# A gated delta rule's block inverse: where the first level is spread to block-diagonal form

## The chip, the cores and the metric

The kernel runs on one core of a Trainium2 chip. The metric is device time in microseconds (us) for one launch, from its first to its last instruction. A core has five engines with queues of their own: TensorE (PE in the profile, with its weight loads as PEld), VectorE (DVE), ScalarE (ACT), GpSimd (POOL) and SyncE (SP), which issues the DMAs. Each engine works through its queue in order, and the queues are held together by semaphores only.

## The reference, cut to what matters

Two transformer layers are computed on a (2, 1024, 256) input: a gated delta rule with 32 value heads and a mixture of experts, then grouped attention and a second mixture. The change lies in the delta rule. In the reference it goes by chunks of 64 tokens:

```python
M = jnp.where(strict, bc[..., :, None] * jnp.exp(diff) * jnp.einsum('nbhtd,nbhsd->nbhts', kc, kc), 0.0)
A = jnp.where(incl, scale * jnp.exp(diff) * jnp.einsum('nbhtd,nbhsd->nbhts', qc, kc), 0.0)
Tinv = jax.scipy.linalg.solve_triangular(I + M, jnp.broadcast_to(I, M.shape), lower=True)
u0 = jnp.einsum('nbhts,nbhsd->nbhtd', Tinv, bc[..., None] * vc)
w = jnp.einsum('nbhts,nbhsd->nbhtd', Tinv, (bc * jnp.exp(G))[..., None] * kc)
# scan over chunks: u = u0 - w S;  o = A u + qd S;  S = exp(gC) S + kd^T u
```

What matters is `Tinv`, the inverse of a unit lower triangular matrix, needed for each head and chunk before the state `S` can move on.

## The kernel before, in words

The kernel takes chunks of 128 tokens. `delta_phase` runs 128 steps, one for each of 16 key heads times 8 chunks; a step covers both batch rows and both value heads of the key head, so four 128x128 matrices (`M = 4` in the code) at once. The steps are pipelined by hand: `body(i, p, live)` on each engine mixes work of step i with work of steps i-1 and i-2, in an order written out line by line. Two steps (p = 0 and p = 1) make one turn of the hardware loop `turns`; where the text says odd and even steps, it means these two.

The inverse of each matrix is grown in levels. Blocks of 2 rows are inverted first, then 4, 8, 16 and 32 (the compact levels 1 to 4, `COMPACT`), then 64 and 128 (pair and half). The compact levels keep the four 32x32 diagonal blocks of all four heads in one 128x128 tile: `r_first` for the first one, `r_cmp` after it. One level goes round three engines:

- `turn_blocks` (L622): PE transposes the compact inverse into `bank[6]`, and `blocks_t` (L1062) copies it to `t_cmp` on DVE.
- `level_block` (L631): PE multiplies `m_cmp` by `r_blk`, the same inverse spread to block-diagonal form (four heads of 128 columns). `join_block` (L1067) puts the product into `z_neg` with a masked copy on DVE.
- `grow_block` (L641): PE multiplies `z_neg` by `t_cmp`; `grown_compact` (L884) and `grown_blocks` (L891) on ACT copy the result out as the next `r_cmp` and `r_blk`.

For the first level, DVE makes `r_first` itself: `first_level` transposes `m_cmp` (L1055) and copies its first sub-diagonal by a mask (L1057). `expand_first` (L878) then spreads `r_first` to `r_blk` on ACT, with four copies of 32 rows each, between `turned_half` (L905) and `grown_half` (L911).

Around that place, the order on DVE is: `first_level`, one tap of the convolution (`conv_ops(4)`, L1011), `copy_half` (`z_half`, L1082), `gates_silu` (L1126), `blocks_t(0)` (L1062), two taps (L1011), `join_block(1)` (L1067), one tap. On PE it is: `turn_blocks(0)` (L622), `grow_half` of the step before (L686, needs `z_half`), `level_block(1)` (L631, needs `t_cmp` and `r_blk`), `updates` of the step before (L696), `grow_block(1)` (L641, needs `z_neg`). On ACT, after `grown_half`, come `update_ends` (L925), `update_rows` (L918), `grown_compact(1)`, `grown_blocks(1)` and `output_rows` (L940), for which `project_output` (L736) on PE waits.

An instruction can carry one wait itself. Where the code asks for more, the others stand ahead of it in the queue as waiting-only instructions; the wait that the code names first is the one that the instruction carries.

Of the kernel before, what the change touches and what calls it, by code (L numbers as in the profile page):

```python
# [14 lines left out]
P = 128  # L15
# [9 lines left out]
SB = 32  # L25
# [326 lines left out]
def delta_phase(nc, A, sh, sem):  # L352

    with ExitStack() as ctx:
        def sb(name, shape, dt=F32):
# [76 lines left out]

        (dve_conv, dve_sq, dve_sv, dve_kqk, dve_m, dve_a, dve_n, dve_r0, dve_z, dve_t, dve_zp, dve_zh, dve_rhs, dve_qs, dve_s,
         dve_o, dve_zs, dve_y, dve_init) = (
            sem("dve_" + n) for n in ("conv", "sq", "sv", "kqk", "m", "a", "n", "r0", "z", "t", "zp", "zh", "rhs", "qs", "s",
                                      "o", "zs", "y", "init"))
# [97 lines left out]
        def _(pe):  # L534
# [9 lines left out]
            def project_a(i, p):  # L544

                need(pe, dve_rhs, i)
                if isinstance(i, int) and i == 0:
                    pe.wait_ge(act_ra, 2)
                project(pair(i, p), 2 * p, pe_pa)

            def project_b(i, p):

                need(pe, dve_qs, i)
                if isinstance(i, int) and i == 0:
                    pe.wait_ge(act_rb, 2)
                project(pair(i, p), 2 * p + 1, pe_pb)
# [4 lines left out]
            def keys_tokens(n, pn):  # L561

                pe.wait_ge(dve_sq, n + 1)
                need(pe, dve_s, n - 1)
                for a, side in enumerate((kt, qt)):
                    for b in range(B):
                        mm = pe.transpose(bank[4][:, (a * B + b) * P:(a * B + b + 1) * P], side(pn, b), ident)
                mm.then_inc(pe_kt, 1)

            def keys_keys(n, pn):  # L570

                need(pe, dve_o, n - 1)
                for b in range(B):
                    mm = pe.matmul(bank[5][:, b * 256:(b + 1) * 256], kt(pn, b), qkv[pn][:, 0:2, b, :], start=True, stop=True)
                mm.then_inc(pe_kqk, 1)

            def keys_state(n, pn):

                need(pe, dve_s, n)
                need(pe, act_ra, n + 3, STEPS)  # L580
                for b in range(B):
                    mm = pe.matmul(bank[0][:, b * 256:(b + 1) * 256], kt(pn, b), state[:, b].rearrange("p r e -> p (r e)"),
                                   start=True, stop=True)
                mm.then_inc(pe_ks, 1)

            def queries_state(n, pn):

                need(pe, act_rb, n + 3, STEPS)
                for b in range(B):
                    mm = pe.matmul(bank[1][:, b * 256:(b + 1) * 256], qt(pn, b), state[:, b].rearrange("p r e -> p (r e)"),  # L590
                                   start=True, stop=True)
                mm.then_inc(pe_qs, 1)

            def project_z(n, pn, b):

                if b == 0:
                    pe.wait_ge(ld_wz, 16 * (n // CH + 1))
                    pe.wait_ge(ld_h[pn], 16 * (n // 2 + 1))
                    need(pe, act_xt, n - 2)
                for k in range(KT):  # L600
                    mm = pe.matmul(bank[2][:, b * 256:(b + 1) * 256], h_in[pn][:, k, b, :], w_z[:, k, :],  # L601
                                   start=(k == 0), stop=(k == KT - 1))
                if b == B - 1:
                    mm.then_inc(pe_z, 1)

            def turn_v(n, pn):

                pe.wait_ge(dve_sv, n + 1)
                need(pe, dve_y, n)
                for m in range(M):  # L610
                    mm = pe.transpose(bank[3][:, cols(m)], qkv[pn][:, 2 + m % RATIO, m // RATIO, :], ident)
                mm.then_inc(pe_v, 1)

            def turn_blocks(l, n):

                if l == 0:
                    pe.wait_ge(dve_r0, n + 1)
                    need(pe, dve_t, TURNS * n)
                else:
                    pe.wait_ge(act_rc, GROWN * n + l)  # L620
                    pe.wait_ge(dve_z, GROWN * n + l)
# [12 lines left out]
            def grow_block(l, n):  # L634

                pe.wait_ge(dve_t, TURNS * n + l)
                pe.wait_ge(dve_z, GROWN * n + l)
                if l == 1:
                    need(pe, act_rh, n)
                for b in range(NB):  # L640
                    mm = pe.matmul(bank[7][SB * b:SB * (b + 1), 0:P], t_cmp[:, SB * b:SB * (b + 1)],  # L641
                                   z_neg[l][:, b * P:(b + 1) * P], start=True, stop=True)
                mm.then_inc(pe_inv, 1)

            def level_pair(n, pn):

                pe.wait_ge(act_rx, TURNS * (n + 1))
                need(pe, act_k, n + 2, STEPS)
                need(pe, act_sq, n + 2, STEPS)
                pe.sem_inc(sh.apart, 1)  # L650
# [39 lines left out]
            def updates(n):  # L690

                pe.wait_ge(dve_rhs, n + 1)
                pe.wait_ge(act_rh, n + 1)
                pe.wait_ge(act_vb, n + 1)
                for m in range(M):
# [3 lines left out]
            def state_update(n, pn):  # L699

                pe.wait_ge(act_ue, n + 1)
                for b in range(B):
# [4 lines left out]
            def attend(n, pn):  # L707

                pe.wait_ge(act_u, n + 1)
                pe.wait_ge(dve_a, n + 1)  # L710
                need(pe, dve_kqk, n + 2, STEPS)
                for m in range(M):
# [12 lines left out]
            def project_output(n, b):  # L725

                kh = n // CH
                if b == 0:
                    pe.wait_ge(act_xt, n + 1)
                    need(pe, act_u, n + 2, STEPS)  # L730
                    need(pe, act_ue, n + 2, STEPS)
                    if isinstance(n, int) and n == STEPS - 1:
# [17 lines left out]
            def body(i, p, live):  # L750
# [3 lines left out]
                if live(0):  # L754
                    keys_tokens(i, p)
                if live(1):
                    level_block(3, i - 1)
# [3 lines left out]
                    turn_blocks(3, i - 1)  # L761
                    turn_v(i - 1, q)
                    level_block(4, i - 1)
                if live(0):
# [34 lines left out]
                if live(1):  # L799
                    attend(i - 1, q)  # L800
                if live(0):
                    level_block(2, i)
                if live(2):
# [8 lines left out]
        def _(act):  # L812
# [28 lines left out]
            def square_sums(n):  # L841

                need(act, pl_rn, 2 * n - 1)
                for a, side in enumerate((1, 0)):
# [105 lines left out]
            def body(i, p, live):  # L950
# [25 lines left out]
                if live(1):  # L976
                    turned_half(i - 1)
                if live(0):
                    expand_first(i)
                if live(1):  # L980
                    grown_half(i - 1)
# [15 lines left out]
        def _(dve):  # L997
# [54 lines left out]
            def first_level(n):  # L1052
# [100 lines left out]
            def body(i, p, live):  # L1153
# [1121 lines left out]
```

## Time and profile before

| what | us |
|---|---|
| median of 3 runs | 4702.55 (4696.61 to 4703.56) |
| the profiled execution, own time | 4702.82 |
| its span, first to last instruction | 4701.0 |
| steady part of the delta stage looked at | 300 to 2900 |
| in these 2600 us: PE busy | 2454.74 |
| DVE busy | 2126.24 |
| ACT busy | 2116.46 |

The delta stage runs from about 100 to 2990 us. In its steady part PE is busy for 94% of the time, and DVE and ACT for 82% and 81% each. Such shares don't tell which engine the others wait for; for that the rows of one step are read in order of time, each with the idle time before it and what ended it.

### The profile page before, as it was taken

Reading aid. Unit: us, or ns where it says so; the run is one execution under the profiler, and the core shown is the slowest. Engines: PE = TensorE matmul, PEld = TensorE weight load, DVE = VectorE, ACT = ScalarE, POOL = GpSimd, SP = SyncE. Lnnn points to the kernel's source line nnn. Section 1 sums busy time; section 2 is a strip of 40 time slices with the busy share of each in tenths; the row PEclk is TensorE's granted clock in tenths of the full one; section 3 lists DMA queues with packets and bytes.
Section 4 is the critical chain, followed back from the end, with each engine's and each line's share of the span. In section 5 each row is a group of like instructions: output and inputs, shape, how many; then the busy total and the mean of one; then the engine's idle time right before and its main releaser. Section 6 shows DMA issues by size and latency. Waiting matters only on the chain. (4 is left out here: it accounts for less than half of the span.)

```text
span 4701.0 us, 98772 instructions
## 1 busy us (share of the span) xinstructions
PE 4258.5 (91%) x29300; PEld 2293.8 (49%) x29300; DVE 3409.9 (73%) x7856; ACT 2947.0 (63%) x9300; POOL 1003.4 (21%) x1600
## 2 busy tenths in 40 slices
PE   4799999999999999999999999655999999998998
PEld 3455555555555555555555555453222222222445
DVE  5788888888888888888888888556776777773333
ACT  0588888888888888888888888510354445455121
POOL 1133233323322332333233223210000000000221
PEclk6899999999999999999999999876899999999899
DMA  2110010011110110110110111001000000001000
GB/s 71 35 37 27 27 36 28 27 32 30 29 32 23 36 32 23 34 34 23 32 34 26 32 27 32 16 17 30 13 9 14 14 14 14 11 11 42 5 5 9
DMA packets 146505, 119.95 MB, mean 26 GB/s; under 512 B 55873, under 2 KB 122945, under 8 KB 146002
## 3 DMA queue, kind: packets, MB, share of 16 engines
q1 hardware_dynamic: 146386, 118.45, 8.8%
q8 instruction: 65, 1.06, 0.1%
q14 instruction: 54, 0.44, 0.0%
HBM read 74.45 MB, written 6.29 MB: 17 GB/s over the span
## 5 line engine op out<-in xcount | busy, mean ns | idle before, releaser
L1834 DVE TENSOR_REDUCE half_max<-m_ps 128x1 f32<-128x512 f32 x1024 | 688.9, 688 | 289.8 <-PE m_ps L1671 287.4
L1767 ACT ACTIVATE probs<-s_ps 128x1024 f32<-128x1024 f32 x512 | 496.5, 1021 | 523.1 <-PE s_ps L1684 521.1
L1242 POOL TENSOR_TENSOR gated<-o,z_silu 128x512 f32<-128x512 f32 x128 | 210.5, 1644 | 1695.9 <-DVE o L1118 1681.8
L1011 DVE SCALAR_TENSOR_TENSOR conv<-raw,taps,conv 128x512 f32<-128x512 f32 x768 | 551.6, 747 | 0.0
L1702 PE MATMUL pv_ps<-probs,v_unit 128*32 128x512 f32 x2048 | 523.0, 607 | 0.4 <-ACT probs L1767 0.4
L540 PE MATMUL bank<-h_res,w_qkv 128*128 (+1 forms) x1024 | 509.5, 621 | 8.9 <-DMA w_qkv<-in_L_attn_W_qkvz 8.9
L1067 DVE COPY_PREDICATED z_neg<-block_masks_sb,bank 128x512 f32<-128x512 int32 x512 | 374.4, 731 | 128.5 <-PE bank L631 118.5
L1671 PE MATMUL m_ps<-k_rows,q_rows 96*128 96x512 bf16 x1024 | 409.1, 400 | 42.6 <-DMA k_rows<-ones_row 30.6
L1062 DVE COPY t_cmp<-bank 128x128 f32<-128x128 f32 x640 | 185.3, 290 | 359.5 <-PE bank L622 358.7
L891 ACT ACTIVATE r_blk<-bank 32x128 f32<-32x128 f32 x1536 | 405.5, 264 | 13.4
L1671 PEld LDWEIGHTS m_ps<-k_rows,q_rows 96*128 96x128 bf16 x1024 | 98.8, 97 | 503.9 <-DVE half_max L1834 429.9
L1684 PE MATMUL s_ps<-q_rows,k_rows 99*128 99x512 bf16 x1024 | 306.5, 381 | 0.9
L736 PE MATMUL bank<-w_out,o_t 128*128 (+1 forms) x1024 | 290.0, 406 | 11.4 <-ACT o_t L940 0.8
L601 PE MATMUL bank<-w_z,h_in 128*128 128x256 f32 x1024 | 289.3, 405 | 0.0
L925 ACT ACTIVATE u_end<-bank,gate_end 128x128 f32<-128x128 f32 x512 | 146.0, 368 | 201.7 <-PE bank L696 201.7
L631 PE MATMUL bank<-r_blk,m_cmp 128*32 128x128 f32 x4096 | 219.0, 283 | 56.0 <-DVE t_cmp L1062 45.4
L641 PE MATMUL bank<-z_neg,t_cmp 128*32 128x128 f32 x4096 | 219.2, 286 | 48.7 <-DVE z_neg L1067 47.5
L540 PEld LDWEIGHTS bank<-h_res,w_qkv 128*128 128x128 f32 x1024 | 175.1, 190 | 168.6 <-issue 160.1
L878 ACT ACTIVATE r_blk<-r_first 32x128 f32<-32x128 f32 x512 | 157.2, 307 | 103.4 <-DVE r_first L1057 98.9
L736 PEld LDWEIGHTS bank<-w_out,o_t 128*128 128x128 f32 x1024 | 174.7, 190 | 83.5 <-issue 68.0
L1652 POOL TENSOR_TENSOR v_unit<-v_aug,masks_sb 128x256 f32<-128x256 f32 x16 | 11.5, 724 | 919.2 <-PE pv_ps L1702 892.2
L601 PEld LDWEIGHTS bank<-w_z,h_in 128*128 128x128 f32 x1024 | 174.7, 190 | 45.0 <-issue 25.9
(264 smaller groups left out, 8637.4 us busy)
## 6 DMA issues: line engine op xcount, KB each, us to landing
h_in<-h_res SPq DMA_DIRECT2D x128, 256.0 KB, 2.6
decay<-gate_sums SPq DMA_DIRECT2D x128, 256.0 KB, 3.4
q_rows<-qk_rows SPq DMA_DIRECT2D x288, 32.0 KB
w_qkv<-in_L_attn_W_qkvz SPq DMA_DIRECT2D x16, 512.0 KB, 3.7
w_z<-in_L_attn_W_qkvz SPq DMA_DIRECT2D x16, 256.0 KB, 2.9
w_out<-in_L_attn_W_out SPq DMA_DIRECT2D x16, 256.0 KB, 3.2
wmod<-in_L_wmod SPq DMA_DIRECT2D x2, 1536.0 KB, 8.1
qk_rows<-qk_parts SPq DMA_DIRECT2D x16, 192.0 KB, 2.2
```

The costliest lines, as they stand in the source:

```text
L540: mm = pe.matmul(bank[ct % 2][:], w_qkv[:, k, ct * P:(ct + 1) * P], sh.h[:, k, bass.ds(c0 * (B * P), 2 * B * P)], start=(k == 0), stop=(k ...
L601: mm = pe.matmul(bank[2][:, b * 256:(b + 1) * 256], h_in[pn][:, k, b, :], w_z[:, k, :], start=(k == 0), stop=(k == KT - 1))
L641: mm = pe.matmul(bank[7][SB * b:SB * (b + 1), 0:P], t_cmp[:, SB * b:SB * (b + 1)], z_neg[l][:, b * P:(b + 1) * P], start=True, stop=True)
L736: mm = pe.matmul(bank[3][:, b * 256:(b + 1) * 256], o_t[:, b * RATIO + r, :], w_out[:, bass.ds(kh % 2, 1), r * DIM:(r + 1) * DIM].rearrang ...
L891: ins = act.activation(dst[rows, :, rows], head_cols(bank[7][rows, 0:P]), ACT.Copy)
L1011: dve.scalar_tensor_tensor(conv[j][:, a], src, w, conv[j][:, a], ALU.mult, ALU.add).then_inc(dve_conv, 1)
L1067: dve.copy_predicated(z_neg[l][:].rearrange("p (b m c) -> p b m c", b=NB, m=M), sh.block_masks[:, l - 1].rearrange("p (m c) -> p m c", m=M ...
L1671: pe.matmul(m_ps[n % 2][:], q_rows[p][0:DATA, hq, h, qt * P:(qt + 1) * P], k_rows[p][0:DATA, hf * 512:(hf + 1) * 512], start=True, stop=Tr ...
L1684: mm = pe.matmul(s_ps[pair][:, hh * 512:(hh + 1) * 512], k_rows[p1][:, kc * P:(kc + 1) * P], q_rows[p1][:, hq, 2 * pair + hh, :], start=Tr ...
L1702: mm = pe.matmul(pv_ps[32 * h:32 * h + 32, :], v_unit[buf][:, kc, :], probs[slot % 2][:, h, :], start=(kc == 0), stop=(kc == KC - 1))
L1767: act.activation(probs[slot % 2][:, 2 * pair:2 * pair + 2, :].rearrange("p h q -> p (h q)"), s_ps[pair][:], ACT.Exp, scale=float(HD) ** -0 ...
L1834: dve.tensor_reduce(half_max[:, n // 32, n // 2 % 16, n % 2:n % 2 + 1], m_ps[n % 2][:], AX.X, ALU.max).then_inc(red, 1)
```

## The change

- `expand_first` moves from ACT to DVE. It is now one masked copy of 128x512 elements, `r_first` to `r_blk` through `head_mask`, right after `first_level` and ahead of `conv_ops(4)`. It first waits for `r_first` by a waiting-only instruction (`wait_apart`). A new semaphore `dve_rx` tells PE that `r_blk` is there; `act_rx` now counts the four grown levels only.
- Waits are taken out, added and put in another order. On PE some waits on events that other waits imply are gone, and the wait of `level_block` for `t_cmp` (`dve_t`) is moved into `body`, ahead of the other waits. In one turn of the loop (two steps) PE has 21 waiting-only instructions in place of 46. ACT has new waits in `square_sums` and `grown_blocks`, DVE two at the head of a step, in `conv_ops`.

```diff
             def level_block(l, n):
                 if l == 1:
                     pe.wait_ge(act_mc, n + 1)
-                pe.wait_ge(act_rx, TURNS * n + l)
-                pe.wait_ge(dve_t, TURNS * n + l)
+                if l == 1:
+                    pe.wait_ge(dve_rx, n + 1)
+                else:
+                    pe.wait_ge(act_rx, GROWN * n + l - 1)
...
             def turn_output(n):
                 pe.wait_ge(pl_x, n + 1)
-                need(pe, dve_zs, n + 3, STEPS)
...
                 if live(0):
+                    need(pe, dve_t, TURNS * (i) + 1)
                     level_block(1, i)
...
-            def expand_first(n):
-
-                act.wait_ge(dve_r0, n + 1)
-                for b in range(NB):
-                    rows = slice(SB * b, SB * (b + 1))
-                    ins = act.activation(blk_rows[rows, :, rows], head_cols(r_first[rows]), ACT.Copy)
-                ins.then_inc(act_rx, 1)
...
             def grown_blocks(l, n):
                 dst = r_rows if l == GROWN else blk_rows
+                act.wait_ge(pe_inv, GROWN * n + l)
...
+            def expand_first(n):
+
+                wait_apart(dve, sh, dve_r0, n + 1)
+                dve.copy_predicated(r_blk[:].rearrange("p (m b c) -> p m b c", m=M, b=NB),
+                                    head_mask.unsqueeze(1).to_broadcast([P, M, NB, SB]),
+                                    head_cols(r_first[:]).unsqueeze(2).to_broadcast([P, M, NB, SB])).then_inc(dve_rx, 1)
...
                     if convolving:
+                        if 0 in ops:
+                            need(dve, dve_sq, i + 1)
+                            need(dve, dve_sv, i)
...
                     weights_t(i, p)
                     first_level(i)
+                    expand_first(i)
                 conv_ops(4)
```

On DVE, in the loop, from the transpose of the first level to `t_cmp`, before (ISA and REGISTER_ALU rows only work out addresses and counts; `gt_mid` and `gt_vec` are PE's signals for `z_half` and `t_cmp`):

```order
L1055 STREAM_TRANSPOSE n_cmp<-m_cmp 128x128 [waits act_mc]
L1057 COPY_PREDICATED r_first<-block_masks_sb,n_cmp 128x128 [waits dve_n]
L1010 REGISTER_ALU
L1011 ISA [waits dve_conv]
L1011 SCALAR_TENSOR_TENSOR conv<-raw,taps,conv 128x512
L1082 COPY z_half<-bank 128x128 [waits gt_mid]
L1126 SCALAR_TENSOR_TENSOR z_silu<-z_tanh,bank 128x512 [waits pl_gt,act_z]
L1061 ISA
L1062 COPY t_cmp<-bank 128x128 [waits gt_vec]
```

The same place with the change:

```order
L1033 STREAM_TRANSPOSE n_cmp<-m_cmp 128x128 [waits act_mc]
L1035 COPY_PREDICATED r_first<-block_masks_sb,n_cmp 128x128 [waits dve_n]
L1040 COPY_PREDICATED r_blk<-block_masks_sb,r_first 128x512 [waits dve_r0]
L988 REGISTER_ALU
L989 ISA [waits dve_conv]
L989 SCALAR_TENSOR_TENSOR conv<-raw,taps,conv 128x512
L1067 COPY z_half<-bank 128x128 [waits gt_mid]
L1111 SCALAR_TENSOR_TENSOR z_silu<-z_tanh,bank 128x512 [waits pl_gt,act_z]
L1046 ISA
L1047 COPY t_cmp<-bank 128x128 [waits gt_vec]
```

One row of 128x512 has come in, with a wait for the row ahead of it, and `z_half` and `t_cmp` stand behind it.

On PE, in the loop, from `turn_blocks(0)` to `turn_output`, before (the last wait named in a row is the one that the instruction carries itself):

```order
L622 MATMUL bank<-masks_sb,r_first 128x128 [waits dve_t,dve_r0]
L686 MATMUL bank<-z_half,t_half 64x64 [waits dve_zh,act_th]
L686 MATMUL bank<-z_half,t_half 64x64 x3
L628 REGISTER_ALU [waits act_mc]
L631 MATMUL bank<-r_blk,m_cmp 32x128 [waits dve_t,act_rx]
L631 MATMUL bank<-r_blk,m_cmp 32x128 x3
L696 MATMUL bank<-rhs,r_inv 128x128 [waits act_vb,act_rh,dve_rhs]
L696 MATMUL bank<-rhs,r_inv 128x128 x3
L637 ISA [waits dve_t]
L641 MATMUL bank<-z_neg,t_cmp 32x128 [waits act_rh,dve_z]
L641 MATMUL bank<-z_neg,t_cmp 32x128 x3
L722 MATMUL bank<-masks_sb,scaled 128x128 [waits dve_zs,pl_x]
```

The same place with the change:

```order
L610 MATMUL bank<-masks_sb,r_first 128x128 [waits dve_r0]
L672 MATMUL bank<-z_half,t_half 64x64 [waits dve_zh,act_th]
L672 MATMUL bank<-z_half,t_half 64x64 x3
L452 REGISTER_ALU
L621 MATMUL bank<-r_blk,m_cmp 32x128 [waits dve_rx,act_mc,dve_t]
L621 MATMUL bank<-r_blk,m_cmp 32x128 x3
L681 MATMUL bank<-rhs,r_inv 128x128 [waits act_rh,dve_rhs]
L681 MATMUL bank<-rhs,r_inv 128x128 x3
L627 REGISTER_ALU [waits dve_t]
L629 MATMUL bank<-z_neg,t_cmp 32x128 [waits dve_z]
L629 MATMUL bank<-z_neg,t_cmp 32x128 x3
L706 MATMUL bank<-masks_sb,scaled 128x128 [waits pl_x]
```

The matmuls stand in the same order. The product by `r_blk` now carries the wait for `t_cmp` itself; before, it carried the one for `r_blk`, and the one for `t_cmp` stood in a waiting-only instruction ahead of it.

## Rows read from the trace of the kernel before

**Rows 1.** The head of the page: span and number of instructions.

```profile
span 4701.0 us, 98772 instructions
```

**Rows 2.** Steady delta stage: us, then busy PE, PEld, DVE, ACT, POOL, clock, DMA.

```profile
300.00:2900.00 2600.00, 2454.74 (x21098) 1533.54 (x21099) 2126.24 (x5015) 2116.46 (x7700) 811.16 (x1287) 1.00 0.10 30
```

**Rows 3.** Timeline of DVE, an odd step: start, us, instruction, [idle before <-releaser].

```profile
1511.70 0.74 DVE L1067 COPY_PREDICATED z_neg<-block_masks_sb,bank 128x512 f32<-128x512 int32 x1 [0.15 <-PE bank L631]
...
1514.35 0.68 DVE L1033 TENSOR_TENSOR kqk<-bank,masks_sb 128x512 f32<-128x512 f32 x1
...
1518.71 0.31 DVE L1055 STREAM_TRANSPOSE n_cmp<-m_cmp 128x128 f32<-128x128 f32 x1
1519.18 0.31 DVE L1057 COPY_PREDICATED r_first<-block_masks_sb,n_cmp 128x128 f32<-128x128 int32 x1 [0.16 <-DVE n_cmp L1055]
1519.39 0.75 DVE L1011 SCALAR_TENSOR_TENSOR conv<-raw,taps,conv 128x512 f32<-128x512 f32 x1
1520.06 0.29 DVE L1082 COPY z_half<-bank 128x128 f32<-128x128 f32 x1
...
1520.85 0.29 DVE L1062 COPY t_cmp<-bank 128x128 f32<-128x128 f32 x1
...
1522.38 0.72 DVE L1067 COPY_PREDICATED z_neg<-block_masks_sb,bank 128x512 f32<-128x512 int32 x1
1522.99 0.74 DVE L1011 SCALAR_TENSOR_TENSOR conv<-raw,taps,conv 128x512 f32<-128x512 f32 x1
1525.44 0.29 DVE L1062 COPY t_cmp<-bank 128x128 f32<-128x128 f32 x1 [1.71 <-PE bank L622]
...
1532.91 0.29 DVE L1062 COPY t_cmp<-bank 128x128 f32<-128x128 f32 x1 [0.55 <-PE bank L622]
```

**Rows 4.** Timeline of DVE, the even step that follows, and the next step's first row.

```profile
1533.95 0.74 DVE L1067 COPY_PREDICATED z_neg<-block_masks_sb,bank 128x512 f32<-128x512 int32 x1 [0.15 <-PE bank L631]
...
1535.46 1.13 DVE L1090 SCALAR_TENSOR_TENSOR rhs<-bank,ks_scale,v_beta 128x128 f32<-128x128 f32 x4 [0.16 <-ACT v_beta L856]
...
1536.69 0.69 DVE L1033 TENSOR_TENSOR kqk<-bank,masks_sb 128x512 f32<-128x512 f32 x1
...
1556.31 0.74 DVE L1067 COPY_PREDICATED z_neg<-block_masks_sb,bank 128x512 f32<-128x512 int32 x1 [0.16 <-PE bank L631]
```

**Rows 5.** Timeline of PE over these steps, matmuls.

```profile
1509.02 0.43 PE L641 MATMUL bank<-z_neg,t_cmp 128*32 128x128 f32 x8
1509.38 1.13 PE L590 MATMUL bank<-state,qkv 128*128 128x256 f32 x4
...
1520.49 0.45 PE L686 MATMUL bank<-z_half,t_half 64*64 64x64 f32 x8
1521.29 0.43 PE L631 MATMUL bank<-r_blk,m_cmp 128*32 128x128 f32 x8 [0.35 <-DVE t_cmp L1062]
...
1523.15 0.43 PE L641 MATMUL bank<-z_neg,t_cmp 128*32 128x128 f32 x8 [0.35 <-DVE z_neg L1067]
1523.51 0.66 PE L722 MATMUL bank<-masks_sb,scaled 128*128 128x128 f32 x4
...
1526.73 1.13 PE L736 MATMUL bank<-w_out,o_t 128*128 x4
...
1533.35 0.43 PE L631 MATMUL bank<-r_blk,m_cmp 128*32 128x128 f32 x8
...
1543.63 0.42 PE L631 MATMUL bank<-r_blk,m_cmp 128*32 128x128 f32 x8 [0.35 <-DVE t_cmp L1062]
```

**Rows 6.** Timeline of ACT, the same odd step.

```profile
1519.52 1.26 ACT L878 ACTIVATE r_blk<-r_first 32x128 f32<-32x128 f32 x4 [0.73 <-DVE r_first L1057]
...
1522.97 1.14 ACT L925 ACTIVATE u_end<-bank,gate_end 128x128 f32<-128x128 f32 x4 [1.56 <-PE bank L696]
...
1525.73 0.69 ACT L940 ACTIVATE o_t<-bank,norm_w_sb 128x512 f32<-128x512 f32 x1
```

**Rows 7.** Groups by line and shape, 300 to 2900 us: busy us, mean ns.

```profile
L1076 DVE COPY_PREDICATED z_pair<-block_masks_sb,bank 128x128 f32<-128x128 int32 x234 | 57.6, 296 | 0.0
```

More of the change, by code:

```diff
@@ L431, in delta_phase @@
                                       "ue", "z", "gsq", "xt"))
-        (dve_conv, dve_sq, dve_sv, dve_kqk, dve_m, dve_a, dve_n, dve_r0, dve_z, dve_t, dve_zp, dve_zh, dve_rhs, dve_qs, dve_s,
+        (dve_conv, dve_sq, dve_sv, dve_kqk, dve_m, dve_a, dve_n, dve_r0, dve_rx, dve_z, dve_t, dve_zp, dve_zh, dve_rhs, dve_qs, dve_s,
          dve_o, dve_zs, dve_y, dve_init) = (
-            sem("dve_" + n) for n in ("conv", "sq", "sv", "kqk", "m", "a", "n", "r0", "z", "t", "zp", "zh", "rhs", "qs", "s",
+            sem("dve_" + n) for n in ("conv", "sq", "sv", "kqk", "m", "a", "n", "r0", "rx", "z", "t", "zp", "zh", "rhs", "qs", "s",
                                       "o", "zs", "y", "init"))
@@ L544, in project_a @@
             def project_a(i, p):
-                need(pe, dve_rhs, i)
-                if isinstance(i, int) and i == 0:
-                    pe.wait_ge(act_ra, 2)
                 project(pair(i, p), 2 * p, pe_pa)
             def project_b(i, p):
-                need(pe, dve_qs, i)
-                if isinstance(i, int) and i == 0:
-                    pe.wait_ge(act_rb, 2)
                 project(pair(i, p), 2 * p + 1, pe_pb)
@@ L563, in keys_tokens @@
                 pe.wait_ge(dve_sq, n + 1)
-                need(pe, dve_s, n - 1)
                 for a, side in enumerate((kt, qt)):
@@ L570, in keys_keys @@
             def keys_keys(n, pn):
-                need(pe, dve_o, n - 1)
+                pe.wait_ge(dve_sq, n + 1)
                 for b in range(B):
@@ L579, in keys_state @@
                 need(pe, dve_s, n)
-                need(pe, act_ra, n + 3, STEPS)
                 for b in range(B):
@@ L586, in queries_state @@
             def queries_state(n, pn):
-                need(pe, act_rb, n + 3, STEPS)
+                need(pe, dve_s, n)
                 for b in range(B):
@@ L598, in project_z @@
                     pe.wait_ge(ld_h[pn], 16 * (n // 2 + 1))
-                    need(pe, act_xt, n - 2)
                 for k in range(KT):
@@ L608, in turn_v @@
                 pe.wait_ge(dve_sv, n + 1)
-                need(pe, dve_y, n)
                 for m in range(M):
@@ L637, in grow_block @@
                 pe.wait_ge(dve_z, GROWN * n + l)
-                if l == 1:
-                    need(pe, act_rh, n)
                 for b in range(NB):
@@ L645, in level_pair @@
             def level_pair(n, pn):
-                pe.wait_ge(act_rx, TURNS * (n + 1))
-                need(pe, act_k, n + 2, STEPS)
-                need(pe, act_sq, n + 2, STEPS)
+                pe.wait_ge(act_rx, GROWN * (n + 1))
                 pe.sem_inc(sh.apart, 1)
@@ L693, in updates @@
                 pe.wait_ge(act_rh, n + 1)
-                pe.wait_ge(act_vb, n + 1)
                 for m in range(M):
@@ L699, in state_update @@
             def state_update(n, pn):
+                pe.wait_ge(act_k, n + 1)
                 pe.wait_ge(act_ue, n + 1)
@@ L710, in attend @@
                 pe.wait_ge(dve_a, n + 1)
-                need(pe, dve_kqk, n + 2, STEPS)
                 for m in range(M):
@@ L729, in project_output @@
                     pe.wait_ge(act_xt, n + 1)
-                    need(pe, act_u, n + 2, STEPS)
-                    need(pe, act_ue, n + 2, STEPS)
                     if isinstance(n, int) and n == STEPS - 1:
@@ L756, in body @@
                 if live(1):
+                    need(pe, dve_t, TURNS * (i - 1) + 3)
                     level_block(3, i - 1)
@@ L761, in body @@
                     turn_blocks(3, i - 1)
+                    need(pe, dve_y, i - 3 + 2)
                     turn_v(i - 1, q)
+                    need(pe, dve_t, TURNS * (i - 1) + 4)
                     level_block(4, i - 1)
@@ L801, in body @@
                 if live(0):
+                    need(pe, dve_t, TURNS * (i) + 2)
                     level_block(2, i)
@@ L841, in square_sums @@
             def square_sums(n):
+                act.wait_ge(pe_kt, n + 1)
                 need(act, pl_rn, 2 * n - 1)
@@ L977, in body @@
                     turned_half(i - 1)
-                if live(0):
-                    expand_first(i)
-                if live(1):
                     grown_half(i - 1)
```

2 lines of the change are left out of this document (removed).

## The prediction

> **What bounds the kernel now.** I start from the span [rows 1] and the busy times of the delta stage, where the whole change lies. In its steady part PE is busy for 2455 of 2600 us, DVE for 2126, ACT for 2116, with the clock granted in full [rows 2]. By shares PE is the bound, and DVE and ACT look equally loaded. So the shares don't say what 0.9 us more on DVE and 1.3 us less on ACT are worth; the order of events in one step does.
>
> The timelines tell it. From `z_neg` at 1511.70 to the tap at 1522.99 DVE's rows stand back to back; the one idle entry after the first row is 0.16 us behind `n_cmp`, a wait of DVE for its own result [rows 3]. At its first row DVE waited for PE (0.15 us), and after the last it is idle for 1.71 us. In the same stretch it is PE that waits: `level_block(1)` at 1521.29 sat idle for 0.35 us until `t_cmp` (L1062), `grow_block(1)` at 1523.15 as long until `z_neg` (L1067) [rows 5]. ACT waits for `r_first` for 0.73 us, and then until PE's `updates` for 1.56 us before `u_end` [rows 6].
>
> So a step is a ring: DVE from `z_neg` of level 4 to `t_cmp` of level 0 (9.4 us), PE through `level_block(1)` and `updates`, ACT from `u_end` to `o_t` (1522.97 to 1526.42), PE from `project_output` at 1526.73 to `level_block(4)` at 1533.35, and DVE again at 1533.95. The trace itself shows that a delay on DVE goes round it whole. In the even step `kqk` comes 2.74 us after the step's `z_neg`, in the odd one 2.65 us [rows 3, 4]. `level_block(1)` then comes 9.68 us after it against 9.59 [rows 3 to 5], and the next step's `z_neg` 22.36 us after it against 22.25 [rows 3, 4]. About 0.09 us late on DVE is about 0.11 us on the step, in every pair of steps. Nothing between takes it up.
>
> **The new copy on DVE.** It goes in between `r_first` and the tap L1011, in the middle of that stretch, with `z_half` and `t_cmp` queued behind it, for which PE waits. Now the tap starts 1519.39 - 1519.18 = 0.21 us after `r_first` [rows 3]. With the change the copy first waits for `r_first` to be finished. The trace has that twin: `r_first` itself waits for `n_cmp`, an instruction as long (0.31 us both), and starts 0.47 us after it. Then the copy runs; a masked copy of the same 128x512 shape with the same broadcasts is L1067, behind which the next row starts after 1522.99 - 1522.38 = 0.61 us [rows 3]. So the tap, `z_half` and `t_cmp` come 0.47 + 0.61 - 0.21 = **0.87 us later**.
>
> L1067 reads PSUM and the new copy SBUF. The rows show no price for that: 128 columns of a masked copy take 0.31 us from SBUF (`r_first`) and 296 ns from PSUM (`z_pair`) [rows 3, 7]. The Trainium skill, VectorE: DVE Perf Modes, section on the TRN2 errata, gives a fixed part of 58 cycles for a copy from SBUF and 120 from PSUM at 0.96 GHz; by that the new copy would be some 0.06 us shorter than its twin (an estimate from that page), and the end some 8 us lower than mine. The two rows don't bear it out.
>
> Bounds of this term: below, if the copy runs at two columns a cycle. From 128 to 512 columns the spacing goes from 0.21 to 0.61 us, so 512 columns take 0.53 us of it and half of them 0.27; the term would be 0.60. Above, if nothing overlaps its end: the longest masked copy of this shape in the rows takes 0.74 us, and 0.47 + 0.74 - 0.21 = 1.00 [rows 3].
>
> **What goes from ACT.** Four copies, 1.26 us, from 1519.52 to 1520.78 [rows 6]. On the ring they are worth nothing. PE's `level_block(1)` needs both `r_blk`, ready at 1520.78, and `t_cmp`, ready at 1520.85 + 0.29 = 1521.14; the second is later. And ACT's next work needs PE's `grow_half`, which starts at 1520.49 and needs `z_half` [rows 5]; behind it ACT still has 1.56 us to spare. With the change `r_blk` is ready about 1520.4, and `t_cmp` about 1522.0, later still.
>
> **The waits on PE.** In two steps 25 waiting-only instructions go. Most stood in a running stream and cost nothing: `turn_output` (L722), with one ahead of it, starts 0.36 us after the L641 it follows (1523.51 - 1523.15), and `queries_state` (L590), with none, also 0.36 us (1509.38 - 1509.02) [rows 5]. What counts is a wait that ends last. `level_block` has `t_cmp` in a waiting-only instruction and starts 1521.29 - 1521.14 = 0.15 us after it; `grow_block` carries its wait for `z_neg` itself and starts 1523.15 - 1523.10 = 0.05 us after it [rows 3, 5]. Now `level_block` carries it too, which gives back 0.10 us where `t_cmp` is what it waits for: on level 1, on level 3, and on level 4, which starts 0.15 us after `t_cmp` as well (1532.91 + 0.29 and 1533.35) [rows 3, 5]. On level 2 `t_cmp` is ready at 1525.73, and PE goes on to `project_output` only at 1526.73; its own stream is later there. The gain on level 4 counts in every other step: in the even ones the stretch starts from `v_beta` of ACT instead [rows 4]. So 2.5 x 0.10 = **0.25 us back**; bounds 0 and 0.30.
>
> **The rest.** The two new waits at the head of DVE's step are for events of the step before. In the even step they stand in a queue that is short of time there, the idle entry of 0.16 us before `rhs` [rows 4]; I count 0.03, with bounds 0 and 0.10. New waits on ACT are carried by copies that waited for the same event or a later one, and cost nothing. If they cost, it is on the ACT part of the ring. POOL, SP and the DMAs are not touched.
>
> **The sum.** 0.87 - 0.25 + 0.03 = 0.65 us for each of 128 steps: 83 us. The profiled execution took 4702.8 us (the median of the runs is 4702.55, the same), so 4786 us. With the bounds, 0.60 - 0.30 = 0.30 and 1.00 + 0.10 = 1.10 us a step give 4741 and 4844.
>
> **The rivals.**
> - *Nothing comes back.* The 0.15 us are not the form of the wait but PE's way from `t_cmp` to a tile of 32 rows. Then 0.87 + 0.03 = 0.90 a step, 4818 us. For it: in one place only (level 1) the trace shows PE idle ahead; on levels 3 and 4 the stream is near. Chance 0.14.
> - *A fast copy.* The new copy, SBUF to SBUF, runs at twice the columns: 0.60 - 0.25 + 0.03 = 0.38, 4751 us. Against it: `r_first` is such a copy and no faster than `z_pair` from PSUM [rows 3, 7]. The Trainium skill, VectorE: DVE Perf Modes, section on what auto-detection actually checks, grants two results a cycle where a single source and the destination are in SBUF. By that rule the mask would have to count as no source; the rows speak against it. Chance 0.07.
> - *Faster: PE's queue was the hidden bound.* Each of the 12.5 waiting-only instructions a step gives back the 0.10 us seen in `level_block`: 1.25 - 0.87 = 0.38 gained, 4654 us. It needs 9 of the 12.5 on the ring; I find 3, and L722 against L590 speaks against the others. Chance 0.06.
> - *No change.* Another path sets the step, and the longer DVE stretch only eats into DVE's 1.71 us of idle behind it [rows 3]: about 4703 us. Against it stand PE's two idle entries of 0.35 us and the even steps. Or the change does what its form says, and `r_blk` from ACT was what PE waited for; the 0.36 us between `r_blk` and `t_cmp` rule that out. Chance 0.05.
>
> **How the numbers follow.** The forecast, slower by 83 us, has 0.68. A measurement of this kernel can tell some 0.2% (9 us) from no change. Slower by more: forecast, nothing back, fast copy, 0.68 + 0.14 + 0.07 = 0.89. Within 0.2%: 0.05. Faster: 0.06. The range takes in the first three cases, 4740 to 4830, which leaves out the last two and the outermost end of the bounds, where every term would come out dearest at once.
>
> **What would show it.** In the new trace: a masked copy of about 0.72 us on DVE between `r_first` and the tap, with 0.16 us of idle ahead of it; the tap 1.08 us after `r_first`; PE's idle time ahead of `level_block(1)` up from 0.35 to about 1.1 us, still ended by `t_cmp`; `level_block` 0.05 us after `t_cmp`; `u_end` on ACT waiting longer than 1.56 us; steps of some 22.95 us. I am wrong if the copy is under 0.5 us, if PE's idle ahead of `level_block(1)` grows by much less than the copy took, or if the stretches on PE without idle have become shorter.

## The result: 93 us slower, and the profile after

The changed kernel takes 4796.5 us (median of 4, 4789.5 to 4803.7), the kernel before, run beside it, 4703.1 us. The ratio is 1.020, 95% interval 1.0179 to 1.0221. The forecast was 4786 us, 83 us more; measured are 93 us more.

The head of the page and the windows view of the steady stretch, as in [rows 1, 2]:

```profile
span 4798.6 us, 97003 instructions
```

```profile
300.00:2900.00 2600.00, 2373.05 (x20504) 1480.11 (x20503) 2145.18 (x4985) 1920.25 (x7019) 771.64 (x1243) 1.00 0.10 29
```

PE is busy 82 us less in the same 2600 us and did 594 matmuls fewer (20504 against 21098): it waits more. The clock is still granted in full, so the clock is not what the steps lost by. DVE is busy only 19 us more, although its steps carry a copy of 0.73 us more: it gets through fewer steps.

The timeline of DVE in an even step, answering to [rows 3, 4]:

```profile
1532.11 0.49 DVE L986 TENSOR_SCALAR conv<-raw,taps 128x512 f32 x1 [0.28 <-issue]
...
1538.18 0.30 DVE L1033 STREAM_TRANSPOSE n_cmp<-m_cmp 128x128 f32<-128x128 f32 x1
1538.63 0.30 DVE L1035 COPY_PREDICATED r_first<-block_masks_sb,n_cmp 128x128 f32<-128x128 int32 x1 [0.16 <-DVE n_cmp L1033]
1539.09 0.73 DVE L1040 COPY_PREDICATED r_blk<-block_masks_sb,r_first 128x512 f32<-128x512 int32 x1 [0.15 <-DVE r_first L1035]
1539.72 0.73 DVE L989 SCALAR_TENSOR_TENSOR conv<-raw,taps,conv 128x512 f32<-128x512 f32 x1
1540.37 0.28 DVE L1067 COPY z_half<-bank 128x128 f32<-128x128 f32 x1
...
1541.17 0.28 DVE L1047 COPY t_cmp<-bank 128x128 f32<-128x128 f32 x1
...
1542.69 0.71 DVE L1052 COPY_PREDICATED z_neg<-block_masks_sb,bank 128x512 f32<-128x512 int32 x1
```

The new copy (L1040) takes 0.73 us with 0.15 us of idle time ahead of it, and the tap starts 1539.72 - 1538.63 = 1.09 us after `r_first`, where before it was 0.21. The two new waits at the head of the step stand ahead of the first tap (L986), which has an idle entry of 0.28 us there. `rhs` behind it waited for `v_beta` in the kernel before as well [rows 4].

PE in the same step, as in [rows 5]:

```profile
1540.80 0.45 PE L672 MATMUL bank<-z_half,t_half 64*64 64x64 f32 x8 [0.98 <-DVE z_half L1067]
1541.50 0.43 PE L621 MATMUL bank<-r_blk,m_cmp 128*32 128x128 f32 x8 [0.26 <-DVE t_cmp L1047]
1541.86 1.16 PE L681 MATMUL bank<-rhs,r_inv 128*128 128x128 f32 x8
1543.46 0.43 PE L629 MATMUL bank<-z_neg,t_cmp 128*32 128x128 f32 x8 [0.45 <-DVE z_neg L1052]
```

Here the loss shows: 0.98 us (0.89 in the odd step) in which PE stands still until `z_half`, ahead of `grow_half`, where before there was no entry. Ahead of `level_block(1)` the idle time has become shorter, 0.26 in place of 0.35 us. What sets the step there is still `t_cmp`: it ends at 1541.17 + 0.28 = 1541.45, `level_block(1)` starts 0.05 us later, and `updates` (L681) follows without idle time. Ahead of `grow_block(1)` (L629) PE waits longer, 0.45 in place of 0.35 us, because `z_neg` comes 1542.69 - 1541.45 = 1.24 us after the end of `t_cmp`, as before, while `level_block(1)` comes sooner after it. ACT, as in [rows 6]:

```profile
1541.28 0.43 ACT L892 ACTIVATE r_inv<-bank 64x128 f32<-64x128 f32 x2 [3.12 <-PE bank L672]
1543.18 1.14 ACT L906 ACTIVATE u_end<-bank,gate_end 128x128 f32<-128x128 f32 x4 [1.46 <-PE bank L681]
```

**Where the time lies.** I compared the starts of `keys_keys` on PE, one per step, in the two profiled executions. Their 127 intervals take 2834.3 us before and 2918.3 after, 84.0 more. A further 1.7 us lie ahead of the first and 1.3 between the last and the end of the stage's last `project_output`. That makes 87.0 us in the delta stage. The spans differ by 97.6; the other 10.6 lie behind the delta stage, where no line was changed: 5.0 by the end of the attention stage and 5.6 in the feed-forward stage behind it, where the windows show a clock of 0.92 against 0.95 over 370 us. They do not come with the longer steps: in the profiled execution of `wait_form` below, whose steps are those of the changed kernel, the part behind the delta stage takes 1668.2 us as in the kernel before, and not 1678.8. Over the 13 kernels, one profiled execution each, it goes from 1665 to 1680. The 21 executions of the kernel before beside one of the experiments go from 4698 to 4716 us, so such a difference occurs without any edit. Differences of some 10 us between two kernels are therefore read from the steps.

The step times (from one `keys_keys` to the next, median over 45 even and 45 odd steps) set the experiments side by side:

| kernel | time, us | against the kernel before, 95% | step, even / odd, us |
|---|---|---|---|
| before | 4702 | | 22.36 / 22.25 |
| changed | 4796.5 | 1.0179 to 1.0221 | 23.05 / 22.84 |
| `waits_only` | 4676.4 | 0.9930 to 0.9958 | 22.18 / 21.98 |
| `copy_only` | 4782.1 | 1.0155 to 1.0185 | 23.02 / 22.84 |
| `wait_form` | 4790.1 | 1.0171 to 1.0198 | 23.04 / 22.85 |
| `copy_twice` | 4920.2 | 1.0443 to 1.0474 | 24.00 / 23.81 |
| `copy_same_count` | 4809.6 | 1.0219 to 1.0247 | 23.21 / 23.11 |
| `waits_form` | 4711.1 | 1.0009 to 1.0027 | 22.36 / 22.25 |
| `late_taps` | 4702.4 | 0.9992 to 1.0010 | 22.36 / 22.15 |
| `late_taps_act` | 4658.5 | 0.9894 to 0.9921 | 21.98 / 21.86 |
| `half_early` | 4668.1 | 0.9901 to 0.9935 | 21.98 / 21.86 |
| `half_early_ue` | 4665.3 | 0.9901 to 0.9931 | 21.97 / 21.85 |
| `half_early_ue_act` | 4663.9 | 0.9897 to 0.9932 | 21.99 / 21.86 |

### The profile page after: what moved, and what is told of

It is laid out like the page before. It is cut to its first block and busy times, and to the rows that moved or that the text cites. A ratio compares the mean times of both kernels' runs of the same rounds, so it can differ in the third digit from the quotient of the medians.

```text
span 4798.6 us, 97003 instructions
## 1 busy us (share of the span) xinstructions
PE 4254.6 (89%) x29300; PEld 2285.3 (48%) x29300; DVE 3498.7 (73%) x7984; ACT 2795.4 (58%) x8788; POOL 989.4 (21%) x1600
## 5 line engine op out<-in xcount | busy, mean ns | idle before, releaser
L892 ACT ACTIVATE r_inv<-bank 64x128 f32<-64x128 f32 x256 | 55.3, 265 | 391.5 <-PE bank L672 391.5
L629 PE MATMUL bank<-z_neg,t_cmp 128*32 128x128 f32 x4096 | 219.4, 286 | 62.7 <-DVE z_neg L1052 60.7
```

## Experiments

### The two halves of the change, each alone

`waits_only` is the changed kernel with the copies back on ScalarE:

```diff
             def body(i, p, live):                        # scalar
                     turned_half(i - 1)
+                    expand_first(i)
                     grown_half(i - 1)
...
             def body(i, p, live):                        # vector
                     first_level(i)
-                    expand_first(i)
...
             def level_block(l, n):
-                if l == 1:
-                    pe.wait_ge(dve_rx, n + 1)
-                else:
-                    pe.wait_ge(act_rx, GROWN * n + l - 1)
+                pe.wait_ge(act_rx, TURNS * n + l)
...
```

> The changed kernel with the four copies back on ScalarE; all edits of waits stay. Theory (a ring through DVE, PE and ACT; level_block starts 0.09 us sooner after t_cmp when it carries that wait itself): 0.09 us back on levels 1, 3 and every other step on 4, less up to 0.10 us for the two new waits at the head of DVE's step, so 0.12 to 0.22 us a step, 15 to 28 us under the kernel before, about 4680 us; PE's idle time ahead of level_block(1) falls from 0.35 to about 0.26 us. Rival 1 (the edits of waits are worth nothing, the 0.09 us come with the longer idle time of PE): 4703 us, level_block 0.15 us after t_cmp. Rival 2 (PE's queue of waits was a bound of its own, hidden in the changed kernel behind DVE): 12.5 waits of 0.09 us a step, some 140 us under, about 4560 us.

Measured: 4676.4 us, 25 under the kernel before; odd steps 0.27 us shorter, even ones 0.18. The edits of the waits are worth time by themselves, in the size of the theory, and `level_block(1)` starts 0.055 us after the end of `t_cmp`; both rivals fall.

`copy_only` is the kernel before with nothing but the copy moved:

```diff
             def body(i, p, live):                        # scalar
-                    expand_first(i)
...
             def body(i, p, live):                        # vector
                     first_level(i)
+                    expand_first(i)
...
             def level_block(l, n):
-                pe.wait_ge(act_rx, TURNS * n + l)
+                if l == 1:
+                    pe.wait_ge(dve_rx, n + 1)
+                else:
+                    pe.wait_ge(act_rx, GROWN * n + l - 1)
                 pe.wait_ge(dve_t, TURNS * n + l)
...
```

> The kernel before with the copy on DVE and nothing else; the waits stand as before. Theory: the tap, z_half and t_cmp come 0.87 us later in each of 128 steps and nothing comes back: 111 us over the kernel before, about 4814 us, about 18 us over the changed kernel; level_block(1) 0.15 us after t_cmp. Rival (the copy costs only what the whole change costs, and the edits of waits do nothing): 4796 us.

Measured: 4782.1 us, 80 over the kernel before and not 111. Against the kernel before `t_cmp` of level 0 comes 0.87 us later in the odd step, as expected, but `level_block(1)` only 0.77, and levels 3 and 4 each win 0.09 more. That is the gain that I had put down to the edits of the waits, in a kernel that has none of them. Nor does the rival explain it, since `waits_only` has the gain too: -25 and +80 make +55, and the whole change has +93 (in the 127 steps alone -28 and +82, against +84). The two halves count one gain twice.

`wait_form` was to take this gain out of the changed kernel, by the order in which `level_block` names its waits (shown for level 1; the other three levels have the same edit):

```diff
-                    need(pe, dve_t, TURNS * (i) + 1)
                     level_block(1, i)
...
                     pe.wait_ge(act_rx, GROWN * n + l - 1)
+                pe.wait_ge(dve_t, TURNS * n + l)
```

> The changed kernel, in which level_block of all four levels names the wait for t_cmp last, so that it stands in a waiting-only instruction again; all other waits that the change removed stay away. Theory (the form of this one wait is what gives time back): 0.09 us later on levels 1, 3 and every other step on 4, 0.22 us a step, 29 us over the changed kernel, about 4825 us. Rival (the other removed waits on PE gave the time back): as the changed kernel, 4796 us.

Measured: 4790.1 us, with the steps of the changed kernel to 0.01 us. By the expectation the rival won; the records of the trace say otherwise. They show what PE's sequencer did ahead of `level_block` of level 3, in an odd step of the kernel before, of `copy_only` and of `wait_form` (us from the step's `keys_keys`, duration in ns; S162, in the two others S163, is the count of `t_cmp`, S143 that of `r_blk` from ScalarE):

```
before     17.972 292 DVE COPY t_cmp           raises S162
           18.303  51 PE  EVENT_SEMAPHORE      waits for S162
           18.379 107 PE  LDWEIGHTS level_block waits for S143
           18.410 269 PE  MATMUL level_block
copy_only  18.745 292 DVE COPY t_cmp           raises S163
           18.906  48 PE  FUSED_REGOPS         waits for S143
           19.090 106 PE  LDWEIGHTS level_block waits for S163
           19.092 297 PE  MATMUL level_block
wait_form  18.749 293 DVE COPY t_cmp           raises S163
           18.911  48 PE  FUSED_REGOPS         waits for S143
           19.095 106 PE  LDWEIGHTS level_block waits for S163
           19.097 297 PE  MATMUL level_block
```

In the kernel before the matmul starts 18.410 - 18.264 = 0.15 us after the end of `t_cmp`, behind an instruction that only waits; in the two others 0.05 us, and the weight load carries the wait for `t_cmp` itself. `wait_form` has the order of the kernel before in its code, and yet not in what ran.
### The same form, without the side effect

Two kernels hold the count at five, and with it the form. `copy_same_count` is the kernel before with the copy on DVE, where it raises ScalarE's count; `level_block` and its waits are as in the kernel before. Against `copy_only`:

```diff
             def level_block(l, n):
-                if l == 1:
-                    pe.wait_ge(dve_rx, n + 1)
-                else:
-                    pe.wait_ge(act_rx, GROWN * n + l - 1)
+                pe.wait_ge(act_rx, TURNS * n + l)
                 pe.wait_ge(dve_t, TURNS * n + l)
...
             def level_pair(n, pn):
-                pe.wait_ge(act_rx, GROWN * (n + 1))
+                pe.wait_ge(act_rx, TURNS * (n + 1))
...
             def expand_first(n):
-                                    head_cols(r_first[:]).unsqueeze(2).to_broadcast([P, M, NB, SB])).then_inc(dve_rx, 1)
+                                    head_cols(r_first[:]).unsqueeze(2).to_broadcast([P, M, NB, SB])).then_inc(act_rx, 1)
```

> The kernel before with the copy on DVE, which now raises ScalarE's count for r_blk itself, so that this count stays at five a step. In copy_only it was four a step, no longer the number that t_cmp is counted with, and the records of that run show that level_block then carries the wait for t_cmp itself, although its code is the same. Here the wait for t_cmp stands in an instruction of its own again. Theory (0.09 us a level by the form of that wait): the whole 0.87 us a step show, with up to 0.10 us taken up in every other step: 105 to 115 us over the kernel before, 4807 to 4817 us, about 30 us over copy_only; level_block 0.15 us after t_cmp. Rival (a longer idle time of PE shortens its way from t_cmp by itself): as copy_only, 4782 us, level_block 0.05 us after t_cmp.

Measured: 4809.6 us, 107 over the kernel before, steps 0.85 (even) and 0.86 us (odd) longer. The timeline of PE shows `level_block(1)` of this kernel, and below it that of `copy_only`:

```profile
1527.45 0.43 PE L631 MATMUL bank<-r_blk,m_cmp 128*32 128x128 f32 x8 [0.35 <-DVE t_cmp L1058]
```

```profile
1540.13 0.42 PE L634 MATMUL bank<-r_blk,m_cmp 128*32 128x128 f32 x8 [0.26 <-DVE t_cmp L1061]
```

The 0.35 us of the kernel before [rows 5] are back, with the copy on DVE. So it is not a longer idle time of PE that shortens its way from `t_cmp`, and the full price of the copy is 0.85 to 0.86 us a step.

`waits_form` is `waits_only` in which `level_block` names its waits in the order of the kernel before (again shown for level 1); there both counts are five, and the form follows:

```diff
-                    need(pe, dve_t, TURNS * (i) + 1)
                     level_block(1, i)
...
                 pe.wait_ge(act_rx, TURNS * n + l)
+                pe.wait_ge(dve_t, TURNS * n + l)
```

> The kernel waits_only, in which level_block names the wait for t_cmp last; with five counts a step on both sides that wait then stands in an instruction of its own, as in the kernel before. All other waits that the change takes away stay away, the copies are on ScalarE. Theory: nothing is left of the gain of 25 us, 4700 to 4706 us; level_block 0.15 us after t_cmp. Rival (the other waits gave the gain): 4676 us.

Measured: the steps are those of the kernel before to 0.01 us (22.36 and 22.25), and `level_block(1)` waits 0.35 us again:

```profile
1544.28 0.43 PE L619 MATMUL bank<-r_blk,m_cmp 128*32 128x128 f32 x8 [0.35 <-DVE t_cmp L1045]
```

So all the other edits of waits together, on PE, ACT and DVE, change no step, and the form of this one is worth the 0.18 and 0.27 us of `waits_only`. The time, 4711.1 us, lies 9 us over the kernel before, 5 over what I expected. The profiled execution, which is 3.8 us longer than that of the kernel before, has 1.6 us of it in the steps and the rest around them; why the median lies higher still stays open.

### Twice the cost

`copy_twice` does the copy twice, the second time behind a wait for the first:

```diff
-                wait_apart(dve, sh, dve_r0, n + 1)
-                dve.copy_predicated(r_blk[:].rearrange("p (m b c) -> p m b c", m=M, b=NB),
+                for k in range(2):
+                    if k == 0:
+                        wait_apart(dve, sh, dve_r0, n + 1)
+                    else:
+                        wait_apart(dve, sh, dve_rx, 2 * n + 1)
+                    dve.copy_predicated(r_blk[:].rearrange("p (m b c) -> p m b c", m=M, b=NB),
...
-                    pe.wait_ge(dve_rx, n + 1)
+                    pe.wait_ge(dve_rx, 2 * n + 2)
```

> The changed kernel with the copy done twice, the second behind a wait for the first. Theory (every us between z_neg of level 4 and t_cmp of level 0 goes round the ring): the second copy starts 0.73 + 0.16 = 0.89 us after the first, so 0.89 us a step, 114 us over the changed kernel, about 4910 us; PE's idle time ahead of level_block(1) grows by the same 0.89 us. Rival (DVE's idle 1.7 us behind z_neg takes up a part): PE's idle grows, but the step by less, below 4860 us.

Measured: 4920.2 us, 124 over the changed kernel. DVE's timeline:

```profile
1546.45 0.73 DVE L1044 COPY_PREDICATED r_blk<-block_masks_sb,r_first 128x512 f32<-128x512 int32 x1 [0.15 <-DVE r_first L1035]
1547.34 0.73 DVE L1044 COPY_PREDICATED r_blk<-block_masks_sb,r_first 128x512 f32<-128x512 int32 x1 [0.15 <-DVE r_blk L1044]
```

The second starts 0.89 us after the first, as expected, and `t_cmp` comes 0.88 us later, but `level_block(1)` 0.97 and the step 0.96 to 0.97. The 0.09 on top are the form of the wait once more: with the count for the copy at two a step, the matmul of level 1 carries the wait for the copy, and an instruction of its own that for `t_cmp`. DVE's 1.7 us of idle time behind `z_neg` took up nothing: the rival falls.

### The place of the copy

If DVE's stretch to `t_cmp` is what costs, work that need not stand in it can leave it. `late_taps` puts the taps behind `z_neg` of level 1, into DVE's idle time:

```diff
                     expand_first(i)
-                conv_ops(4)
                     copy_half(i - 1)
-                    gates_silu(i, p)
                     blocks_t(0, i)
-                conv_ops(5, 6)
+                    gates_silu(i, p)
                     join_block(1, i)
-                conv_ops(7)
+                conv_ops(4, 5, 6, 7)
```

> The changed kernel with another order on DVE: behind the new copy come z_half, t_cmp of level 0, z_silu, z_neg of level 1, and only then the four taps that stood among them, in DVE's idle time. Theory (the place on the ring counts, not the load of DVE): t_cmp no longer waits for DVE but for PE's turn of r_first, about 0.9 us sooner than in the changed kernel; PE's idle time ahead of level_block(1) and ahead of grow_block(1) goes; a step becomes 0.4 to 0.55 us shorter than in the kernel before, 50 to 70 us, about 4640 us, faster than both. Rival (the load of DVE counts, the taps come back as a wait for them behind): above the kernel before, 4720 to 4800 us.

`late_taps_act` is the same order with the copies on ScalarE, put back as in `waits_only`:

> The same order on DVE, with the four copies of ScalarE in place of the masked copy, and the changed kernel's waits. Theory: with the taps out of the way the copy on DVE costs only what z_half comes later than PE's grow_half could start, 0.05 to 0.15 us a step, so this is 6 to 19 us under late_taps, about 4628 us. Rival (the copy on DVE costs its 0.87 us wherever it stands): about 110 us under late_taps.

Measured: 4702.4 and 4658.5 us. The first is 94 us under the changed kernel and level with the kernel before, the second 44 under both. The direction holds: DVE does the same work in `late_taps` as in the changed kernel, in another order. The sizes miss, and the copy still costs 44 us where I expected 6 to 19. PE's timeline of `late_taps` shows what comes last now:

```profile
1540.79 0.45 PE L672 MATMUL bank<-z_half,t_half 64*64 64x64 f32 x8 [0.32 <-DVE z_half L1067]
1541.17 0.43 PE L621 MATMUL bank<-r_blk,m_cmp 128*32 128x128 f32 x8
1541.85 1.13 PE L681 MATMUL bank<-rhs,r_inv 128*128 128x128 f32 x8 [0.26 <-ACT r_inv L892]
```

`level_block(1)` no longer waits, as expected. But `z_half` stands behind the copy on DVE, `grow_half` waits for it, ACT's `r_inv` for `grow_half`, and `updates` for `r_inv`: a second path from DVE to `updates`, which comes 0.3 to 0.4 us later than in `late_taps_act`. My estimate had not followed it.

`half_early` puts `z_half` ahead of the copy:

```diff
                     first_level(i)
-                    expand_first(i)
                     copy_half(i - 1)
+                    expand_first(i)
                     blocks_t(0, i)
```

> The kernel late_taps with z_half ahead of the new copy instead of behind it. In late_taps PE waited 0.23 to 0.32 us for z_half ahead of grow_half, and updates then for ScalarE's r_inv. Theory (z_half's place behind the copy is the whole 44 us between late_taps and late_taps_act): grow_half runs without idle time of PE ahead of it, a step becomes 0.3 us shorter than in late_taps, about 4660 us, as late_taps_act; the copy on DVE is then hidden. Rival (the copy itself, through r_blk or DVE's load, still costs): within 10 us of late_taps, 4692 us or more.

Measured: 4668.1 us, 34 under `late_taps` (42 in the 127 steps), steps equal to those of `late_taps_act` to 0.01 us. DVE's timeline:

```profile
1519.78 0.30 DVE L1035 COPY_PREDICATED r_first<-block_masks_sb,n_cmp 128x128 f32<-128x128 int32 x1 [0.16 <-DVE n_cmp L1033]
1519.99 0.28 DVE L1067 COPY z_half<-bank 128x128 f32<-128x128 f32 x1
1520.24 0.73 DVE L1040 COPY_PREDICATED r_blk<-block_masks_sb,r_first 128x512 f32<-128x512 int32 x1
1521.00 0.29 DVE L1047 COPY t_cmp<-bank 128x128 f32<-128x128 f32 x1
```

`z_half` fills the time in which the copy waited for `r_first`, so the idle entry of 0.15 us is gone, and PE's `grow_half` has none either. The same copy on the same engine that cost 0.86 us a step now costs nothing against the four copies on ScalarE in the same order.

Last, a small cost that the change itself brings. `state_update` has a new wait for `k_tok` there, named first, so that its old wait for `u_end` went into an instruction of its own; it comes 0.09 us later against `u_end` than before. `half_early_ue` turns the two round, and `half_early_ue_act` has the copies on ScalarE besides:

```diff
-                pe.wait_ge(act_k, n + 1)
                 pe.wait_ge(act_ue, n + 1)
+                pe.wait_ge(act_k, n + 1)
```

> The kernel half_early, in which state_update names the wait for u_end first, so that its first instruction carries it. In the changed kernel that wait stands in an instruction of its own, and state_update came 0.09 us later against u_end than in the kernel before. Theory: with the taps out of the way PE's stream from state_update to project_output sets the step, and 0.09 us a step come back, 8 to 12 us under half_early. Rival (o_t on ScalarE sets project_output, as in the kernel before): as half_early.

> The kernel half_early_ue with the four copies on ScalarE in place of the masked copy. Theory (the copy is hidden on either engine): the same time within 8 us. Rival (ScalarE's 1.26 us are worth something once DVE no longer sets the step, or DVE's copy still costs): a difference of over 15 us, to one side or the other.

Measured: 4665.3 and 4663.9 us, both level with `half_early`. `state_update` comes 0.09 us sooner against `u_end`, but `project_output` only 0.01: it starts 0.34 us after the end of ScalarE's `o_t` in both, so `o_t` sets it, the rival's case. And with the taps out of the way and `z_half` ahead of the copy it makes no difference which engine does the copy. These four kernels, from 4658.5 to 4668.1 us, are under both kernels.

## Why the forecast came out, point by point

- **The new copy, 0.87 us a step.** Held. `copy_same_count` shows 0.85 to 0.86 with the other terms taken out, the tap comes 0.87 us later in odd steps, and the copy runs as its twin L1067 does. The rival of a fast copy falls by the row itself, 0.73 us from SBUF beside 0.71 us from PSUM for `z_neg`. That also measures what the Trainium skill, VectorE: DVE Perf Modes, section on the TRN2 errata, says of the fixed part, by which the copy would have been some 0.06 us shorter than its twin (an estimate from that page): here it is not.
- **ACT's copies, nothing.** Held: `copy_same_count` loses the whole 0.86 us although ACT has 1.26 us less to do.
- **The waits on PE, 0.25 us back.** The size held: 0.09 us in place of 0.10, on levels 1, 3 and 4, where the even steps lose the last to `v_beta`. The cause was half seen. I took the gain for an effect of the edits to `level_block`. They do bring it (`waits_only`), but moving the copy alone brings it as well, through the count of four a step: I expected 111 us of `copy_only`, and 80 were measured. The rival "nothing comes back" is out: the same matmul on the same tile starts 0.055 us after `t_cmp` when it carries the wait and 0.147 when it does not, so the form it is. Only its time comes out where the form is held (`copy_same_count`, 4810 us against its 4818).
- **The rest, 0.03 us.** The new waits on DVE cost about 0.01 us in even steps (`rhs` 0.100 us later than in the kernel before, 0.091 in `copy_only`). I had overlooked the new wait of `state_update`; beside `copy_only` the even steps' `project_output` is 0.03 us later, the odd ones' not at all. That this wait is the reason is not shown: taking it back (`half_early_ue`) moved `project_output` by 0.01. In `waits_form`, which has all these waits, the steps are those of the kernel before.
- **Where PE would wait.** Here a step failed. I wrote that PE's idle time ahead of `level_block(1)` would go up from 0.35 to about 1.1 us, and that I was wrong if it grew by much less than the copy took. It fell to 0.26. The idle time went to `grow_half`, one instruction earlier in PE's queue, which waits for `z_half`; I had named `z_half` as queued behind the copy, and not followed who waits for it. For the same reason ACT's wait ahead of `u_end` did not grow beyond 1.56 us but fell to 1.46: ACT's `r_inv` ahead of it came 0.86 us later and `u_end` only 0.77. That the sum was spared is luck: both waits of PE hang on DVE's same queue. In `late_taps`, where I made the same omission, it cost 34 of the 62 us that I had expected to gain (`half_early` shows them). Part of the rest is a gain sized too high: a step of `half_early` is 0.38 us shorter than before, and I had expected 0.4 to 0.55.
- **The hidden bound in PE's queue.** Out: `waits_form` lacks these waits and has the steps of the kernel before. The sign that I had named for it, that a stretch on PE without idle entries becomes shorter, could not tell it from my own forecast: from `project_output` to `level_block(4)` PE takes 6.43 us with the change in place of 6.61, and these 0.18 us are the gains on levels 3 and 4.
- **The sum.** 0.65 us a step were forecast, and 84.0 / 127 = 0.66 measured. The delta stage took 87 us more, near the 83 forecast; the median lies 10 us above the forecast, and as far as the profiled pair tells, that lies in stages that nobody changed.

## What to carry over

Price an added instruction by its place: the same masked copy cost 0.86 us a step ahead of work that another engine waits for, and nothing once the taps stood behind that work and `z_half` ahead of the copy. Behind such a place follow every row of the queue to its own reader, since the first one in the waiting engine's order shows the loss. And when an edit changes how often an event is counted, look at which instruction carries the wait in what runs, since 0.09 us at each of three places turned on that.

## What the runs showed of the hardware

- A wait in an instruction of its own ahead of a matmul costs 0.09 us more from the event to the matmul than one carried by its weight load (0.147 against 0.055 us), where that event comes last. In the loop the order in the code alone does not decide which of the two a wait becomes: with both counts at five a step it did (`waits_only`, `waits_form`), with four and five it did not (`wait_form`).
- DVE's wait for its own last result leaves 0.15 to 0.16 us of idle time behind an instruction of 0.30 us and behind one of 0.73 us alike (`copy_twice`), and another instruction between the two takes its place (`half_early`).
